# First score pass on rounded queries and keys in 32-row tiles, without the stacks

**Trace summary.** How to read it: one execution, slowest core, us unless ns; L and a number is a source line. 1 busy time by engine, 2 the same in 40 slices (tenths; PEclk the granted TensorE clock), 3 DMA queues, 4 the chain that set the end, 5 groups by cost and what they waited for, 6 DMA issues and landing times.

```text
span 499.6 us, 15068 instructions
## 1 busy us (share of the span) xinstructions
PE 440.3 (88%) x4606; PEld 358.6 (72%) x4606; DVE 373.8 (75%) x930; ACT 323.7 (65%) x686; POOL 304.6 (61%) x459
## 2 busy tenths in 40 slices
PE   3969999999497989989899898999989899898884
PEld 2859888888275777878677686777767777776664
DVE  3337888886365878869788787978879788897873
ACT  2325666656226778767687777778768687776691
POOL 3125656664005767768676777867778776776861
PEclk9978999999867999989999999999999999998986
DMA  5534544441735445465644646555364654645111
GB/s 151 165 111 144 175 164 174 158 164 68 167 63 131 90 106 128 96 138 123 152 102 118 127 99 144 119 145 122 90 137 116 144 114 123 130 103 128 55 47 42
DMA packets 49401, 60.87 MB, mean 122 GB/s; under 512 B 5923, under 2 KB 35604, under 8 KB 49364
## 3 DMA queue, kind: packets, MB, share of 16 engines
q1 hardware_dynamic: 49364, 60.41, 47.2%
HBM read 11.80 MB, written 4.19 MB: 32 GB/s over the span
## 4 chain that ended last, share of the span: by engine, by line
PE 24%; SPq 23%; issue 15%; DMA 14%; DVE 8%; ACT 7%; POOL 6%; POOLq 1%; ACTq 1%; DVEq 1%
SPq L326 11%; DMA q_stack<-q_lo 10%; SPq L328 5%; SPq L310 5%; PE bank L960 5%; ACT big L527 3%; PE bank L988 3%; PE bank L926 3%; PE bank L802 2%; DMA q_stack<-m_row 2%; PE bank L962 2%; POOL big L446 2%; DMA xnT_all<-L_ffn_W 2%; ACT big L533 2%; DVE stats L598 1%
## 5 line engine op out<-in xcount | busy, mean ns | idle before, releaser
L723 DVE TENSOR_REDUCE neg_max<-bank 128x2 f32<-128x256 f32 (+1 forms) x256 | 138.6, 550 | 64.5 <-PE bank L962 62.0
L437 POOL TENSOR_SCALAR_AFFINE_SELECT big<-big 128x256 f32<-128x256 f32 (+1 forms) x192 | 98.1, 524 | 92.6 <-ACT big L527 92.5
L960 PE MATMUL bank<-k_stack,q_stack 96*128 96x256 f32 x512 | 128.1, 341 | 22.6 <-DMA q_stack<-q_lo 18.9
L527 ACT ACTIVATE big<-bank 128x512 f32<-128x512 f32 x192 | 113.9, 594 | 37.5 <-PE bank L988 34.7
L446 POOL TENSOR_TENSOR big<-big 128x512 f16<-128x512 f32 x90 | 126.5, 1419 | 14.5 <-ACT big L533 14.5
L533 ACT CAST big<-big 128x512 f16<-128x512 f32 x192 | 116.4, 617 | 18.3 <-POOL big L437 14.1
L960 PEld LDWEIGHTS bank<-k_stack,q_stack 96*128 96x128 f32 x512 | 83.9, 199 | 44.2 <-issue 14.0
L988 PE MATMUL bank<-q_stack,k_stack 97*128 97x512 f32 x192 | 94.1, 492 | 12.3 <-DMA q_stack<-m_row 11.6
L715 DVE TENSOR_TENSOR big<-big 128x512 f16<-128x512 f32 x102 | 94.8, 935 | 0.2 <-ACT big L533 0.2
L962 PE MATMUL bank<-causal,identb 128*128 128x256 bf16 x256 | 75.3, 294 | 0.0
L1009 PE MATMUL bank<-v_w,big 128*128 128x33 f16 x768 | 66.8, 179 | 2.8 <-DVE big L715 2.8
(11 more groups left out here) (122 smaller groups left out, 735.9 us busy)
## 6 DMA issues: line engine op xcount, KB each, us to landing
q_stack<-q_hi SPq DMA_DIRECT2D x64, 256.0 KB, 4.3
big<-big SPq DMA_DIRECT2D x32, 321.0 KB, 2.5
q_stack<-q_lo SPq DMA_DIRECT2D x64, 128.0 KB, 3.8
x_in<-L_attn_x SPq DMA_DIRECT2D x32, 128.0 KB, 2.1
x_in<-L_attn_x SPq DMA_DIRECT2D x16, 256.0 KB, 3.1
out<-zth SPq DMA_DIRECT2D x16, 256.0 KB, 3.1
k_stack<-k_parts SPq DMA_DIRECT2D x30, 128.0 KB, 2.6
k_stack<-k_parts SPq DMA_DIRECT2D x34, 64.0 KB, 2.2
```

The lines of the kernel that those rows point to most:

```text
L437: nc.gpsimd.affine_select(out=upper, in_=upper, compare_op=ALU.is_ge, fill=0.0, base=0, pattern=[[0, heads], [1, 128]], channel_multiplier ...
L527: nc.scalar.activation(probs[:, t, :], bank[4 + t % 2][:, :], ACT.Exp).then_inc(exp_ok, 1)
L723: nc.vector.tensor_reduce(neg_max[:, b % 2, blk, 2 * pair:2 * pair + 2], bank[2 + u % 2][:, :].rearrange("p (h k) -> p h k", h=2)[:, :, 0: ...
L960: mm(at[:, T * i:T * i + T], q_stack[0:KR, h % R, c, h // R, 128 * blk:128 * blk + 128], k_stack[0:KR, h // R, kc, :], start=(i == 0), sto ...
```

**Timings so far.**

- median of 3 runs: 499.7 us (497.8 to 500.44)
- span of the profiled execution: 499.6 us
- TensorE (PE) busy: 440.3 us, 88%
- VectorE (DVE) busy: 373.8 us, 75%
- ScalarE (ACT) busy: 323.7 us, 65%
- GpSimd (POOL) busy: 304.6 us, 61%
- largest shares of the chain that ended last: PE 24%, SyncE's queue 23%, DMA 14%
- DMA share, 300 to 340 us: 0.53

**Task.**

```python
xn = layernorm(x)                                   # x: 32 sequences, 256 tokens, 128 features
q = (xn @ wq)                                       # 8 heads of 128, in 2 groups of 4
k = einsum('bkhl,ld->bkhd', xn @ wk_down, wk_up)    # 2 key groups, latent 32
v = einsum('bkhl,ld->bkhd', xn @ wv_down, wv_up)
scores = where(causal, einsum('bqhrd,bkhd->bhrqk', q, k) * 128 ** -0.5, min)
s = einsum('bhrqk,bkhd->bqhrd', softmax(scores), v) @ wo
g = silu(xn + 0.3 * routed_ffn(xn))                 # one expert of 8 for each sequence
out = x + s * g
```

**Change tried.** The keys' weights are spread so that each of the four 32-row groups of the array's output holds the same keys (`wkd4`, `k_rep`); the queries of head r already stand in rows 32r to 32r+31 of `q_hi`. The first pass multiplies these 32 rows directly, rounded parts only, and a unit now holds heads r of both groups. The key projection moves one step later and has 128 output rows. The stacks are filled for the second pass alone, with their rows in another order (hi and lo interleaved, then hi again); the remainder of k is written to its stack by VectorE, the rest by DMA, half of the q copies one step later than before.

```diff
-        q_hi = sb("q_hi", [128, CYC, G, T], f32r)
-        q_lo = sb("q_lo", [128, CYC, G, T], f32r)
-        k_parts = sb("k_parts", [G * L, 2, CYC, T], f32r)
+        q_parts = sb("q_parts", [128, 2, CYC, G, T], f32r)
+        q_hi, q_lo = q_parts[:, 0, :, :, :], q_parts[:, 1, :, :, :]
+        k_rep = sb("k_rep", [128, CYC, G, T], f32r)
...
+                def stack_q(pair, r):
+                    c = pair % CYC
+                    done = q_stacked[c // 2][r // 2]
+                    sp.dma_start(q_stack[0:2 * L, r, c:c + 2, :, :].bitcast(f32),
+                                 q_parts[r * L:r * L + L, :, c:c + 2, :, :].bitcast(f32)).then_inc(done, 16)
+                    sp.dma_start(q_stack[2 * L:3 * L, r, c:c + 2, :, :].bitcast(f32),
+                                 q_hi[r * L:r * L + L, c:c + 2, :, :].bitcast(f32)).then_inc(done, 16)
+
                 stack_max(0)
+                stack_max(1)
                 pair = s - 2
                 if s % 2 == 0 and live(pair, looped):
...
+                    stack_q(pair, 0)
+                    stack_q(pair, 1)
+                pair = s - 3
+                if s % 2 and live(pair, looped):
+                    c = pair % CYC
+                    stack_q(pair, 2)
+                    stack_q(pair, 3)
+                    sp.wait_ge(ld_router, 80)
+                    sp.wait_ge(k_hi_ok, pair + o + 2)
+                    for e in range(2):
+                        sp.dma_start(k_stack[e:2 * L:2, c:c + 2, :, :].bitcast(f32),
+                                     k_rep[0:L, c:c + 2, :, :].bitcast(f32)).then_inc(k_stacked[c // 2], 16)
...
-                    nc.scalar.copy(k_parts[:, 0, c, :], k_bank(b, looped)[0:G * L, 0:T]).then_inc(k_hi_ok, 1)
+                    nc.scalar.copy(k_rep[:, b % CYC, :, :], k_bank(b, looped)[:, :].rearrange("p (g t) -> p g t", g=G)).then_inc(k_hi_ok, 1)
...
-                    nc.vector.tensor_tensor(k_parts[:, 1, c, :], k_bank(b, looped)[0:G * L, 0:T], k_parts[:, 0, c, :].bitcast(f32),
-                                            ALU.subtract).then_inc(k_lo_ok, 1)
+                    rows = slice(2 * L, 3 * L)
+                    nc.vector.tensor_tensor(k_stack[rows, b % CYC, :, :], k_bank(b, looped)[rows, :].rearrange("p (g t) -> p g t", g=G),
+                                            k_rep[rows, b % CYC, :, :].bitcast(f32), ALU.subtract).then_inc(k_lo_ok, 1)
...
-                    mm(k_bank(b, looped)[0:G * L, 0:T], wkd[:, :], xnT(b), start=True, stop=True).then_inc(k_ps, 1)
+                    for g in range(G):
+                        last = mm(k_bank(b, looped)[:, T * g:T * g + T], wkd4[:, g, :, :].rearrange("p r l -> p (r l)"), xnT(b), start=True, stop=True)
+                    last.then_inc(k_ps, 1)
...
                 def scores(b, u):
-                    c, blk, pair = b % CYC, u // 4, PAIRS[u % 4]
-                    kc = k_buf(b)
-                    if u in (0, 2):
-                        pe.wait_ge(q_stacked[c // 2][pair % 2], Q_STACK_DMAS * (uses(b, w, CYC) + 1))
+                    c, blk, r = b % CYC, u // R, u % R
+                    rows = slice(L * r, L * r + L)
                     if u == 0:
-                        pe.wait_ge(k_stacked[kc // 2], K_STACK_DMAS * (uses(b + 1, w, CYC) + 1))
+                        pe.wait_ge(q_hi_ok, b + o + 1)
+                        pe.wait_ge(k_hi_ok, b + o + 1)
...
-                    for i in range(2):
-                        h = 2 * pair + i
-                        mm(at[:, T * i:T * i + T], q_stack[0:KR, h % R, c, h // R, 128 * blk:128 * blk + 128], k_stack[0:KR, h // R, kc, :],
-                           start=(i == 0), stop=False)
+                    for g in range(G):
+                        mm(at[:, T * g:T * g + T], q_hi[rows, c, g, 128 * blk:128 * blk + 128], k_rep[rows, c, g, :],
+                           start=(g == 0), stop=False)
                     mm(at[:, :].rearrange("p (h k) -> p h k", h=2)[:, :, 128 * blk:128 * blk + 128], identb[:, :], causal[:, :, :],
                        start=False, stop=True).then_inc(s_ps, 1)
...
                 def shifted(b, t):
                     c, g, part = b % CYC, t // 3, t % 3
+                    if t == 0:
+                        pe.wait_ge(k_stacked[c // 2], K_STACK_DMAS * (uses(b, w, CYC) + 1))
+                        pe.wait_ge(k_lo_ok, b + o + 1)
+                    if t < 2:
+                        pe.wait_ge(q_stacked[c // 2][t], Q_STACK_DMAS * (uses(b, w, CYC) + 1))
```

More of the change, by code:

```diff
@@ L67, in layernorm_mla_attention_times_routed_ffn_gate @@
         causal = sb("causal", [128, 2, 128], bf16)
+        wkd4 = sb("wkd4", [128, G, R, L])
         ones_row = sb("ones_row", [1, 128])
@@ L131, in layernorm_mla_attention_times_routed_ffn_gate @@
         z, th = zth[:, 0:2, :, :], zth[:, 2:4, :, :]
-        q_hi = sb("q_hi", [128, CYC, G, T], f32r)
-        q_lo = sb("q_lo", [128, CYC, G, T], f32r)
-        k_parts = sb("k_parts", [G * L, 2, CYC, T], f32r)
+        q_parts = sb("q_parts", [128, 2, CYC, G, T], f32r)
+        q_hi, q_lo = q_parts[:, 0, :, :, :], q_parts[:, 1, :, :, :]
+        k_rep = sb("k_rep", [128, CYC, G, T], f32r)
         q_stack = sb("q_stack", [128, R, CYC, G, T], f32r)
-        k_stack = sb("k_stack", [128, G, CYC, T], f32r)
-        neg_max = sb("neg_max", [128, 2, TB, H])
+        k_stack = sb("k_stack", [128, CYC, G, T], f32r)
+        neg_max = sb("neg_max", [128, 2, TB, G, R])
         m_row = sb("m_row", [H, T], f32r)
@@ L180, in layernorm_mla_attention_times_routed_ffn_gate @@
         k_stacked = [sem(f"k_stacked{c}") for c in range(CYC // 2)]
+        wkd_ok = sem("wkd_ok")
         q_stacked = [[sem(f"q_stacked{c}{i}") for i in range(2)] for c in range(CYC // 2)]
@@ L193, in layernorm_mla_attention_times_routed_ffn_gate @@
         Q_STACK_DMAS = R * 16
-        K_STACK_DMAS = 2 * G * 16
+        K_STACK_DMAS = 2 * 16
         x_v = x.rearrange("b (j p) d -> b p j d", p=128)
@@ L236, in remainder_of @@
             return (lo_lead, (0, 1, 3).index(t) + 1) if t in (0, 1, 3) else (lo_rest, (2, 4, 5).index(t) + 1)
-        PAIRS = (0, 2, 1, 3)
-        def k_buf(b):
-            return (b + 1) % CYC
         def k_bank(b, looped):
-            return bank[0] if looped or b > BEGUN else bank[6]
+            return bank[0] if looped or b >= BEGUN else bank[6]
         def live(b, looped):
@@ L311, in stack_max @@
                                      m_row[R * g:R * g + R, :].bitcast(f32)).then_inc(m_stacked[b % 2][g], 16)
+                def stack_q(pair, r):
[5 more added lines that the diff above has]
+                                 q_hi[r * L:r * L + L, c:c + 2, :, :].bitcast(f32)).then_inc(done, 16)
                 stack_max(0)
+                stack_max(1)
                 pair = s - 2
                 if s % 2 == 0 and live(pair, looped):
-                    c = pair % CYC
                     made = count(sp, pair + o + 2, looped)
@@ L424, in _, with spread_wkd @@
             run(pool, step1, LAGS1, FIRST1, left=LEFT)
+            def spread_wkd():
+                pool.wait_ge(ld_w1, 32)
+                nc.gpsimd.tensor_copy(wkd4[:, :, :, :], wkd[:, :].rearrange("p (g l) -> p g l", g=G)[:, :, None, :].to_broadcast([128, G, R, L])).then_inc(wkd_ok, 1)
             def step2(s, o, w, looped):
+                if s == 0 and not looped:
+                    spread_wkd()
                 def cut(b, t):
@@ L553, in step2 @@
                         act.wait_ge(q_lo_ok, b + o - CYC + 1)
+                        act.wait_ge(s_ps, SU * (b + o - CYC + 1))
                     act.wait_ge(q_ps, b + o + 1)
@@ L564, in step2 @@
                     leading(s - 4, 0)
-                b = s
+                b = s - 1
                 if live(b, looped):
-                    c = k_buf(b)
-                    if b + 1 >= CYC:
-                        act.wait_ge(k_stacked[c // 2], K_STACK_DMAS * uses(b + 1, w, CYC))
+                    if b >= CYC:
+                        act.wait_ge(k_stacked[b % CYC // 2], K_STACK_DMAS * uses(b, w, CYC))
+                        act.wait_ge(s_ps, SU * (b + o - CYC + 1))
                     act.wait_ge(k_ps, b + o + 1)
-                    nc.scalar.copy(k_parts[:, 0, c, :], k_bank(b, looped)[0:G * L, 0:T]).then_inc(k_hi_ok, 1)
+                    nc.scalar.copy(k_rep[:, b % CYC, :, :], k_bank(b, looped)[:, :].rearrange("p (g t) -> p g t", g=G)).then_inc(k_hi_ok, 1)
                 if live(s - 4, looped):
@@ L717, in maxima @@
                 def maxima(b, u):
-                    blk, pair = u // 4, PAIRS[u % 4]
+                    blk, r = u // R, u % R
                     if u == 0 and b >= 2:
@@ L722, in maxima @@
                     keys = 128 * (blk + 1)
-                    nc.vector.tensor_reduce(neg_max[:, b % 2, blk, 2 * pair:2 * pair + 2],
+                    nc.vector.tensor_reduce(neg_max[:, b % 2, blk, :, r],
                                             bank[2 + u % 2][:, :].rearrange("p (h k) -> p h k", h=2)[:, :, 0:keys],
```

(39 more changed lines are left out.)

**Estimate beforehand.** The prediction took TensorE to set the pace in the attention loop: 500 us less 30 for waits, plus 11 for the key projection and 40 for row changes, about 520 us, 8 times in 10 between 494 and 544 us.

**Outcome.** Slower: a run takes 6.1% more time than it did.

The changed kernel takes 532.8 us (median of 4 runs, 526.6 to 538.3) against 499.0 us for the kernel before on the same chip: ratio 1.061, 95% interval 1.055 to 1.067. It is slower by 33.8 us. The ratio leaves out the run of 538.3 us, which shows a lower granted clock than the others and lies over 1.5% above the fastest.

What follows compares the result with a forecast made beforehand.

Steps and rivals of the forecast that it cites:

- the vanished waits: TensorE's waits in the attention loop for q_stack (18.9 us) and m_row transfers (11.6 us); at most 30.5 us come back.
- The price of a change: On TensorE, switching between 32-row and 128-row matmuls costs 0.14 us, assuming 32 rows cost what 8 do.
- How much the changes add: First score pass: 8 x 2 row changes a sequence, 512 in all, 72 us at the assumed price.
- What of it lies on the path: Of the 72 us for row changes on TensorE, 40 us counted as added time.
- The keys: Key projection becomes two matmuls of 128 columns: 0.92 us instead of 0.58, 11 us more over 32 sequences.
- The copies: ScalarE's and VectorE's larger key copies are off the path; no time counted for them.
- The strongest rival: Row changes on TensorE cost under 0.03 us, both DMA waits regained whole: 483 us; faster by over 0.5% given 0.22.

**Why the prediction was right, and where its sum was not.**

Main cause of the measured outcome: on TensorE, going from 128-row matmuls to 32-row ones and back costs 0.28 us, and the changed first pass does it 256 times; less what the kernel before paid in the same places, that is about 59 us, more than the vanished waits give back. With nothing altered but the score matmuls reading all 128 rows (each score then the sum over four heads), the changed kernel took 475.9 us instead of 532.8; with nothing altered but 32 rows in its score matmuls, the kernel before took 542.9 us instead of 500.6.

- The direction and the time. A slower kernel at 520 us was forecast, within 494 to 544, and 532.8 was measured. The mechanism named for it, changes of rows between score matmuls and mask, is the one that these two runs show. That the sum came as near as it did is partly luck, as the next points show.
- The price of a change. It was worked out as 0.14 us from two spans of the setup, where 8-row and 128-row matmuls alternate, under the assumption that 32 rows cost what 8 do. The chain of the changed kernel has 0.19 us at the way in and 0.09 us at the way out, 0.14 on average. The agreement is luck: the working took 0.115 us for a matmul of 128 f32 columns, but eight of them take 0.89 us in the loop, 0.111 each. With that the setup's spans of 1.06 and 1.98 us leave 0.17 and 0.20 us for a change. The way out of the 32 rows is cheaper in the loop, where the mask's bf16 weights load in 0.10 us against 0.19 us for the f32 weights of the score matmuls.
- What the trace shows of the mechanism. With full rows a score matmul's weights start to load as the mask matmul ahead of it starts; with 32 rows they start 0.21 us later, so the load is no longer hidden. The Trainium skill, page "TensorEngine Tiling (Array Packing)", section "Key Properties", says that changing the tiling mode drains the engine. The trace agrees in that a 32-row matmul takes 0.31 us behind one of 128 rows and 0.12 us behind another of 32; that the array empties in between, no run here shows.
- How much the changes add. All 256 units were priced as new, 72 us. But in the kernel before three of the eight units (score pair and mask) of a sequence were slow already: two behind the matmuls that weight the values (0.46 us instead of 0.37) and one behind the 64-row key projection (0.56). So TensorE's work grew by 1.85 us a sequence, 59 us in all.
- What of it lies on the path. The prediction counted 40 of the 72 us, as some would fall into moments when TensorE would wait anyway and part of the setup's gap might be something else. That step failed: in the changed kernel TensorE waits for almost nothing in this loop, the chain that ended last is 79% TensorE, and all 59 us count.
- What the vanished waits give back. It was put at no more than 30.5 us, the two listed waits for transfers. That step failed too, by less. TensorE's work in a step (one sequence) of the kernel before is what the changed kernel's step holds less the additions, 11.70 - 1.85 - 0.30 = 9.55 us, in a step of 10.72: about 1.17 us of slack, 37 us in 32 sequences (an estimate from the middle of the loop). The list of waits shows less; a busy time with modelled ends can cover part of the gaps. The two errors went opposite ways: 499 - 37 + 59 + 10 is 531 us, a sum that has to come out near the measured time, as its parts were read from the measured steps.
- The keys. 11 us were forecast for the two further records; 0.30 us a sequence, about 10 us, were measured.
- The copies. ScalarE's and VectorE's larger key copies were called off the path. In the changed kernel they are, as both wait for TensorE. With full rows in the score matmuls VectorE is 92% busy and the step 10.18 us, with about 9.66 us of TensorE's work in it: there they would be close to the path.
- The strongest rival, changes that cost little and 483 us. Without the changes of rows the kernel takes 475.9 us, so its other half was sound: with the operands read where the engines wrote them, the kernel is 24.6 us faster than the one before. Its condition was wrong.
- What the prediction didn't have at all is the granted clock. At the start of the attention loop it was at its lower level for about 31 us, against 20 before. The profiled execution took 526.6 us at a mean clock of 0.960; two others took 532.6 and 533.0 us at 0.945. That their longer time is a longer low stretch at the start would fit, but no trace shows it.

**What to carry to other kernels.**

Price every alternation of row counts on TensorE: a small-row matmul between full ones pays on the way in and on the way out, here 0.28 us against 0.37 us for the whole full-row unit. Take off what the matmul in that place pays already: here three of eight paid a part. If small-row matmuls can be put next to each other, only the first of them pays; operands padded with zeros to full rows would avoid the alternation too, which wasn't tried here. In this kernel full rows in the same places, without zeros and so with the sums over four heads, made the difference between 6% slower and 5% faster. When a wait is removed, take the slack of the engine from its work per step rather than from the list of its waits alone.

**What was unexpected of the hardware.**

- A 32-row matmul behind another 32-row one is no slower than a full one: 0.12 us for 256 columns in both. The Trainium skill, page "TensorE: Matmul & The Clock Gate", section "Why this matters for your kernels", has it that a single matmul of 32 rows takes the time of one of 128, and the trace agrees only where the row count doesn't change; behind the mask the same matmul took 0.31 us.
- Runs that alternated row counts had long stretches at the low granted clock, though TensorE was busy by its records through most of them. With full rows in the changed kernel the clock stayed at 1.00 through the start of the loop, and with full rows and the mask cut in two it was low there for about 7 us. With two changes a unit it was at 0.50 until 165 us in the changed kernel, and mostly until about 225 us in the kernel before with 32 rows; with four changes it stayed at 0.50 from 170 us to the end of the loop, and the kernel took 872.6 us where the same order with full rows took 488.0. The kernel before was low for about 20 us as well, while it waited for transfers. What in the alternation keeps the clock low stays open.
- At 1.2 GHz a unit with the mask cut in two and four changes took 1.46 us, against 1.04 us with two changes: 0.42 us more. Not all of it is the price of two changes, as the cut alone, with full rows and at 2.4 GHz, made a unit 0.49 us instead of 0.37.
- Slower score matmuls made the waits for the stacks disappear (18.9 to 5.7 us, 11.6 to 0.2 us) without making anything faster: a wait gone from the list isn't time gained.
